# A graph-attention and feed-forward kernel: the first layer ahead of the down projection, the turning back ahead of up in some steps, and the aggregates ahead of the addition

### What does this kernel compute?

```python
def _L0_gnn_ref(h, src, dst, Wq, Wk, Wv, Wo, ln1_g, ln1_b, ln2_g, ln2_b, W1, b1, W2, b2):
    ...
    e = jnp.einsum('ehd,ehd->eh', k[src], q[dst]) / np.sqrt(DK).astype(np.float32)
    ...  # softmax of e over the edges with one dst
    a = jax.ops.segment_sum(attn[:, :, None] * v[src], dst, num_segments=n)
    a = a.reshape(n, DM)
    o = a @ Wo
    x = _layernorm(h + o, ln1_g, ln1_b)
    f = jax.nn.relu(x @ W1 + b1) @ W2 + b2
    return _layernorm(x + f, ln2_g, ln2_b)

def _L0_ffn_ref(x, w_up, w_down):
    ...
    h = _bitlinear(x, w_up)          # x quantised to int8 by row, w to -1, 0, 1
    h = jax.nn.relu(h)
    h = _ste_round_clamp_int8(h)
    return _bitlinear(h, w_down)

x = x + _L0_gnn_ref(_layernorm(x, axis=-1), src, dst, ...)
x = x + _L0_ffn_ref(_layernorm(x, axis=-1)[None], L0_ffn_w_up, L0_ffn_w_down)[0]
```

### Which lines change?

On TensorE `down` moves from the end of a step behind `hidden` of the next one, so that `hidden` of unit t-1 comes before `down` of unit t-4. `rows_back` can come ahead of `up`: it does in the third of the three edge steps and in the steps that drain the pipeline, and stays behind `up` in the others. The broadcast that stood behind `down` now stands ahead of `hidden`. On VectorE `aggregate` moves ahead of `stage_H` in the steps that read no edge result. All instructions and waits stay what they were; one more step of TensorE at the end holds the last `down`.

```diff
--- before.py
+++ after.py
@@ -453,8 +453,8 @@
                 if k is None:
                     run(0, stage_A)
                     gap("stats")
+                    run(0, aggregate, k)
                     run(4, stage_H)
-                    run(0, aggregate, k)
                 else:
                     run(0, stage_A_edge, k)
                     run(0, aggregate, k)
@@ -1050,25 +1050,28 @@
             def min_unit(u):
                 return min(u, UNITS - 1) if isinstance(u, int) else u
 
-            def step(q, par, scores=None, gaps={}):
+            def step(q, par, scores=None, back_first=True, gaps={}):
                 live = live_at(q, par)
                 gap = lambda name: gaps.get(name, nothing)()
                 run = lambda n, stage, *a: stage(*back(q, par, n), *a) if live(n) else None
                 run(1, hidden, scores)
+                run(4, down)
                 gap("z")
                 run(3, transpose_xq)
                 gap("xqT")
+                if back_first:
+                    run(1, rows_back, live(4))
                 run(3, up)
                 gap("up")
-                run(1, rows_back, live(4))
+                if not back_first:
+                    run(1, rows_back, live(4))
                 run(1, ffn)
                 gap("f")
                 run(0, transpose_x, live(3))
                 gap("xT")
                 run(3, transpose_q2)
                 gap("q2T")
-                run(3, down)
-                gap("down")
+                gap("end")
 
             def edge_transpose(i, r):
                 side, b = divmod(r, 2)
@@ -1147,15 +1150,15 @@
                 now = lambda f, *a: nothing if last else lambda: f(i, *a)
                 before = lambda f, *a: lambda: f(i - 1, *a)
                 seq = lambda *fs: lambda: [f() for f in fs]
-                step(*m_step(h, r, 0), gaps={"xqT": before(edge_v, 0), "xT": before(edge_scores, *m_step(h, r, 0)),
+                step(*m_step(h, r, 0), back_first=False, gaps={"xqT": before(edge_v, 0), "xT": before(edge_scores, *m_step(h, r, 0)),
                                              "q2T": before(edge_v, 1)})
                 if isinstance(i, int) and i == 1:
                     weights_done()
-                step(*m_step(h, r, 1), scores=i - 1, gaps={
+                step(*m_step(h, r, 1), scores=i - 1, back_first=False, gaps={
                     "z": seq(now(edge_transpose, 0), now(edge_transpose, 1)),
                     "xqT": seq(now(edge_transpose, 2), now(edge_transpose, 3)),
                     "xT": now(edge_qk, 0, False), "q2T": now(edge_qk, 1, False),
-                    "down": before(edge_broadcast, 0, last)})
+                    "end": before(edge_broadcast, 0, last)})
                 step(*m_step(h, r, 2), scores=i - 1, gaps={
                     "xqT": before(edge_broadcast, 1, last), "up": before(edge_broadcast, 2, last),
                     "f": before(edge_broadcast, 3, last), "xT": now(edge_qk, 2, False), "q2T": now(edge_qk, 3, False)})
@@ -1180,12 +1183,12 @@
             for t in range(NSTEP0, NODE_UNITS - 1):
                 step(*divmod(t, 2))
             NH = NODE_UNITS // 2
-            step(NH - 1, 1, gaps=dict(output_gaps(0, 0), z=lambda: pe.wait_ge(wo_in, 16)))
+            step(NH - 1, 1, back_first=False, gaps=dict(output_gaps(0, 0), z=lambda: pe.wait_ge(wo_in, 16)))
             with pe.Fori(0, F_ITERS) as i:
                 for par in range(2):
-                    step(NH + i, par, gaps=output_gaps(i + par, 1 - par))
-            step(NH + F_ITERS, 0, gaps=output_gaps(F_ITERS, 1))
-            for t in range(UNITS - 1, UNITS + 3):
+                    step(NH + i, par, back_first=False, gaps=output_gaps(i + par, 1 - par))
+            step(NH + F_ITERS, 0, back_first=False, gaps=output_gaps(F_ITERS, 1))
+            for t in range(UNITS - 1, UNITS + 4):
                 step(*divmod(t, 2))
 
 
```

### Where does the old version spend its time?

How to read it: one execution, slowest core, us unless ns; L and a number is a source line. 1 busy time by engine, 2 the same in 40 slices (tenths; PEclk the granted TensorE clock), 3 DMA queues, 4 the chain that set the end, 5 groups by cost and what they waited for, 6 DMA issues and landing times.

```text
span 718.7 us, 11850 instructions
## 1 busy us (share of the span) xinstructions
PE 602.2 (84%) x3238; PEld 434.3 (60%) x3238; DVE 611.5 (85%) x1619; ACT 435.0 (61%) x803; POOL 515.6 (72%) x645
## 2 busy tenths in 40 slices
PE   2599999998898989899889899888469999999520
PEld 1487776776676767668668667666245555555410
DVE  5635899798898998998998999998979999999861
ACT  0226595675775875875856766867456576675630
POOL 7256768778788787787787788687666777777632
PEclk9999998998998998998989999999779999999765
DMA  3722222132132132132232232125123323332101
GB/s 110 223 67 74 73 71 78 59 105 73 59 104 73 60 103 74 58 103 73 73 107 76 87 112 73 58 66 170 60 73 118 132 96 119 117 122 83 60 30 52
DMA packets 27048, 63.33 MB, mean 88 GB/s; under 512 B 6589, under 2 KB 11845, under 8 KB 26958
## 3 DMA queue, kind: packets, MB, share of 16 engines
q0 software_dynamic: 16640, 51.96, 22.5%
q1 hardware_dynamic: 10358, 10.84, 4.8%
HBM read 37.02 MB, written 21.01 MB: 81 GB/s over the span
## 4 chain that ended last, share of the span: by engine, by line
PE 37%; DVE 26%; issue 18%; ACT 9%; POOL 7%; DVEq 1%; DMA 0%; ACTq 0%; POOLq 0%
PE bank L1098 20%; PE bank L1021 4%; DVE sb L386 4%; DVE sb L439 3%; PE bank L1003 3%; DVE sb L376 3%; ACT sb L651 2%; DVE sb L352 2%; DVE sb L362 2%; PE bank L1129 2%; PE bank L1041 2%; PE bank L1116 1%; ACT sb L706 1%; ACT sb L644 1%; PE bank L1030 1%
## 5 line engine op out<-in xcount | busy, mean ns | idle before, releaser
L1098 PE MATMUL bank<-sb 128*128 128x256 f32 x640 | 156.6, 402 | 0.7 <-ACT sb L711 0.7
L1098 PEld LDWEIGHTS bank<-sb 128*128 128x128 f32 x640 | 126.4, 202 | 20.4 <-ACT sb L711 1.1
L847 POOL DMA_INDIRECT sb<-in_x_dram,sb x80 | 88.5, 1106 | 28.4 <-issue 28.0
L856 POOL DMA_INDIRECT out_dram<-sb x80 | 83.4, 1042 | 32.4 <-issue 27.3
L817 POOL TENSOR_TENSOR sb<-sb 128x1024 f32<-128x1024 f32 x40 | 94.3, 2357 | 9.5 <-DVE sb L376 9.5
L644 ACT ACTIVATE sb<-sb 128x512 int16<-128x512 f32 x80 | 60.7, 806 | 66.4 <-POOL sb L833 66.4
L666 ACT ACTIVATE sb<-bank,sb 128x256 f32<-128x256 f32 x160 | 76.9, 561 | 21.1 <-PE bank L1003 20.7
L1021 PE MATMUL bank<-sb 128*96 128x256 f32 x320 | 84.8, 411 | 0.7 <-issue 0.7
L822 POOL TENSOR_TENSOR sb<-sb 128x6 f32<-128x6 f32 x41 | 57.0, 1391 | 39.1 <-DVE sb L407 38.7
L1116 PE MATMUL bank<-sb 128*128 128x256 f32 x320 | 73.9, 384 | 0.0
L1138 PE MATMUL bank<-sb 128*128 128x512 f32 x160 | 73.1, 600 | 0.0
(11 more groups left out here) (188 smaller groups left out, 1212.4 us busy)
## 6 DMA issues: line engine op xcount, KB each, us to landing
sb<-sb SPq DMA_DIRECT2D x10, 512.0 KB, 3.3
sb<-in_x_dram,sb POOLq DMA_INDIRECT x120, 3.5
out_dram<-sb POOLq DMA_INDIRECT x80, 3.0
sb<-in_L_gnn_Wk_dram SPq DMA_DIRECT2D x1, 1024.0 KB, 5.4
sb<-in_L_gnn_Wq_dram SPq DMA_DIRECT2D x1, 1024.0 KB, 5.5
sb<-in_L_gnn_Wv_dram SPq DMA_DIRECT2D x1, 1024.0 KB, 5.4
sb<-in_L_gnn_Wo_dram SPq DMA_DIRECT2D x1, 1024.0 KB, 8.2
sb<-in_dst_dram SPq DMA_DIRECT2D x1, 390.6 KB
```

The lines of the kernel that those rows point to most:

```text
L847: G.indirect_dma_start(xin[par][:, j, :], None, x[:, :], bass.IndirectOffsetOnAxis(ap=rows_i[:, 2 * u + j:2 * u + j + 1], axis=0)).then_in ...
L856: G.indirect_dma_start(out[:, :], bass.IndirectOffsetOnAxis(ap=sct_i[:, 2 * u + j:2 * u + j + 1], axis=0), res[par][:, j, :], None, bounds ...
L1098: last = T.matmul(EB[m % 2][:, side * ROWS:(side + 1) * ROWS], w[:, k, m * P:(m + 1) * P], hT[:, side, k, :], start=(k == 0), stop=(k == K ...
```

### How long did it take before?

| | |
|---|---|
| median of 3 runs | 715.39 us (715.02 to 717.27) |
| profiled execution: its own time, its span | 720.47 us, 718.7 us |
| TensorE busy | 602.2 us (84%) |
| VectorE busy | 611.5 us (85%) |
| ScalarE busy | 435.0 us (61%) |
| GpSimd busy | 515.6 us (72%) |
| mean granted clock of TensorE | 0.926 |
| chain that ended last | TensorE 37%, VectorE 26%, issue 18%, ScalarE 9%, GpSimd 7% |

### What was expected?

VectorE and TensorE were taken to end the edge stage's waits in turns, with VectorE nearly always busy in the output stage. Edge, output and drain gave 715.4 - 1 - 1 - 0.5 = 712.9, near 713 us; range 705 to 721 us.

### What happened to the run time?

Run time went up by 2.4%.

The changed kernel takes 735.1 us (731.6 to 737.9, four runs) where the kernel before takes 715.6 us (715.0 to 717.3): 1.0239 times, with a 95% interval of 1.020 to 1.028. It is slower, and 735.1 us lies outside the forecast range of 705 to 721 us. The two profiled executions lie closer together (spans of 718.7 and 729.9 us) than the medians do.

What follows compares the result with a forecast made beforehand.

Steps and rivals of the forecast that it cites:

- -0.1 us in every three steps of the edge stage: Edge stage: 1.4 us lost by late down, less 1.2 us in the third step and 0.3 us; -1 us over the stage.
- -1 us in the output stage: Output stage: VectorE busy 77.13 of 80 us, at most 0.46 us a step; 0.1 us taken for each of ten steps.
- -0.5 us in the drain: Steps that drain the pipeline: turning back fills a wait for an eviction, about -0.5 us.
- The first layer fills TensorE's wait for the subtraction: Edge stage: the 1.97 us layer fills TensorE's 2.3 us wait; most is returned as a later wait, 0.3 us per three steps kept.
- The late down costs 1.4 us per three steps: Edge stage, where TensorE is late: down and addition come 1.97 us later, partly filled by aggregates; loss about 1.4 us.
- The aggregates fill 0.5 us of VectorE's wait: Edge stage, where VectorE already waited 2.86 us for down: the aggregates, some 0.5 us, now fill part of the wait.
- The third step shortens by 1.2 us: Edge stage: turning back, 1.18 us, fits the 1.24 us wait ahead of up; aggregates precede the addition; 1.2 us saved.
- The strongest way to the other side that the prediction named: Edge stage on VectorE's path: third step returns nothing, ten late additions at 1.4 us; 726 us, or 720 us if half count.

### Why was the prediction wrong?

The forecast was 713 us, slightly faster, from a balance of small terms: -0.1 us in every three steps of the edge stage, -1 us in the output stage and -0.5 us in the drain. Measured were 735.1 us against 715.6 us, 2.4% slower.

The main cause: TensorE hands over to VectorE through down. In the edge stage of the kernel before, down started 0.1 us behind VectorE's subtraction at the entry to the second of each three steps, 0.4 to 1.0 us behind it at the entry to the third, and 1.2 to 4.1 us behind it at the entry to the first. Putting the first layer, 1.9 us, ahead of down delays the addition at the last two, and VectorE is idle for only 0.3 to 0.8 us from there to the next subtraction (in both kernels), so little of it can be made up. With TensorE's order alone, and the aggregates where they were, the kernel was 1.024 times as long as before, as much as with the whole change, and VectorE's wait for down grew from 19.4 to 51.7 us. With down put back ahead of the first layer only at the entry to the first of each three steps, it was 1.007 times as long. With down late there and nothing else changed, it was 1.012 times, though a good part of that stood in a neighbouring step with a lower granted clock.

Step by step:

- **The first layer fills TensorE's wait for the subtraction, worth 0.3 us per three steps.** This held. The wait is nearly gone (29.1 us before, 4.4 us after), and it was worth as little as said: the step into the second took 16.46 us instead of 16.55 us with TensorE's order alone. There VectorE is busy for nearly the whole step, and the time from its subtraction to its next addition stays 1.12 us.
- **The late down costs 1.4 us per three steps, at the entry to the first step.** Right in mechanism, too small in size, and it left a handover out. With TensorE's order alone the stretch from subtraction to addition grew by 2.4 us there, and by 1.3 us at the entry to the third step, which the forecast had not looked at. In the kernel before, down had ended there 0.8 us ahead of the addition (315.20 and 316.00 us). A slack of 0.8 us does not cover the first layer of 1.9 us, ahead of which that handover now also has a broadcast of 0.5 us. The two steps together grew by 3.0 us.
- **The aggregates fill 0.5 us of VectorE's wait.** This failed. The first operation behind them (L335 in the profile, 128x2, SBUF to SBUF) lasts until GpSimd's long addition of 2.36 us ends, and that addition starts 0.2 to 1.4 us behind the subtraction in the edge steps. Where the addition from the banks stood in between, it ran through at 0.74 us for each half and most of GpSimd's time was over. Now the small operation takes a mean of 1176 ns instead of 514, 26.5 us more in 40 calls. The forecast had read a case of 1.53 us in the kernel before as something that the earlier place would cure, without asking what had started the collision. Moving the aggregates alone made the kernel 1.012 times as long. The Trainium skill says in "SBUF — State Buffer", section "Who interferes with whom", that VectorE and GpSimd share a pair of ports, and that an operation of VectorE in a two-port mode, which one of L335's kind (`tensor_scalar`) can enter, contends for it: whoever comes first holds it for the whole instruction. The trace agrees: L335 ended at 337.37 us, GpSimd's at 337.34 us. Which mode L335 ran in no run shows. By the same section an operation of VectorE with two SBUF inputs contends with a GpSimd instruction that reads SBUF, and one with at most one SBUF input outside the two-port modes does not. The traces agree here too: one with two SBUF inputs took 2.48 us instead of 0.74 us when the long addition was moved under it, and the addition with one input in a bank kept its 0.74 us.
- **The third step shortens by 1.2 us, because turning back fills the wait ahead of up and the aggregates escape GpSimd.** This failed. The aggregates did not escape: the stretched case of 1.53 us moved ahead of the addition and took 2.05 us there. From the addition to the next subtraction the third step of the changed kernel became 1.9 us shorter (14.9 to 12.9 us), but the stretch ahead of that addition became 2.0 us longer (1.75 to 3.75 us). Turning back did move into the wait, but the second layer behind it waits for VectorE's low part of the hidden layer: 1.34 us in one case with TensorE's order alone, where the kernel before waited 0.25 us. What TensorE saved there it waited for later. From the addition at the entry to the third step to the next subtraction, 14.9 us before, 14.2 us were taken with TensorE's order alone: 0.7 us shorter at most. How much of that is clock isn't known.
- **Output stage -1 us, drain -0.5 us.** A step of the output stage took 12.94 us in both, as VectorE is busy in 77 of 80 us of it and its time from subtraction to addition (3.57 us) covers a down that is 1.4 us later. The drain became about a microsecond shorter. Both are small, as forecast.

The strongest way to the other side that the prediction named, late additions on VectorE's path and nothing back from the third step, is what happened, with 726 us given to it. Its sum had one late handover in three instead of two, 1.4 us for it where 2.4 us were measured, and no cost for the aggregates.

The two losses overlap. In the changed kernel VectorE's wait for down is only 21.4 us, hardly more than the 19.4 us before, which would clear TensorE's order of nearly all blame; the time is spent in the stretched operation instead. Only with each part taken away by itself do both show. Into the second and third step the changed kernel's stretch from subtraction to addition (2.54 and 3.75 us) is to the hundredth that of the aggregates moved alone, and the late down hides behind it. Into the first step the stretched operation is free, as down comes later still: 5.74 us, against 3.90 us with the aggregates moved alone and 5.87 us with TensorE's order alone.

TensorE's clock may add something. The mean granted clock went from 0.926 to 0.915. In the edge stage it fell mostly in third steps. In the profiled execution of the kernel before, two of the seven ran at full clock and took 15.5 and 15.8 us, and five at a mean of 0.82 or 0.83 took 19.1 to 19.8 us; in the changed kernel's all seven were clocked down. By the mean clocks and spans, an estimate, TensorE lost 53 us of full-speed time before and 62 us after. How much of these 9 us reached the kernel's time wasn't tried. Nor was turning back ahead of up run by itself, so the 0.7% that stayed with down mended at one handover is shown only to lie in the rest of TensorE's order. The likeliest part, argued from the timeline and not tried alone, is the late down into the third step, where that step was 1.4 us longer than in the kernel before.

### What carries over to other kernels?

- Before an independent product is put ahead of one that another engine waits for, look at each handover by itself: who comes last, and by how much. If the slack is smaller than what goes in, the rest is a delay, and it counts where the waiting engine has hardly a gap until the next handover. Here 1.9 us went into a slack of 0.8 us at one handover, and ahead of an addition that already waited at the other.
- A small SBUF operation of VectorE that starts beside a long SBUF operation of GpSimd can last until that one ends. In this kernel a VectorE operation that reads a bank was the better one to have over the start of GpSimd's long addition, with the small ones behind it.
- Idle time that is filled is not time gained. A wait that one part of a change creates can be covered by one that another part creates, and the waits of the whole then accuse neither; undo the parts one at a time.

### What did the runs show of the hardware?

- A VectorE operation on 128x2 numbers (L335) took 168 ns alone and up to 2128 ns beside a GpSimd addition of 128x1024. In the changed kernel 37 of 40 started within that addition, and all of them ended 0.02 to 0.10 us behind its end. Of the operations that started within it in the kernel before, the additions with one of two inputs in a bank (33) and the statistics with a single input in SBUF (14) kept their time, 0.74 and 0.68 us each.
- Swapping two neighbouring groups of GpSimd, its long addition and the scaling of the rows, made the kernel before 7.4% slower, the largest effect in this study, with no instruction added: VectorE's busy time grew by 54.9 us and the span by 53.4 us. In the changed kernel the same swap cost about 3.3%.
- TensorE's clock fell to half (1.2 instead of 2.4 GHz) for some 7 us in most third steps of the kernel before, and such a step took 3.7 us longer (19.4 against 15.7 us in one and the same execution). Not all of that need be the clock: with the aggregates moved alone, third steps at a mean of 0.79 to 0.81 took 16.3 to 17.7 us. Windows of the kernel before (length, busy PE, PEld, DVE, ACT, POOL, clock, DMA share, GB/s):

```profile
307.00:312.00 5.00, 5.00 (x26) 4.06 (x25) 4.76 (x17) 4.75 (x12) 3.78 (x5) 1.00 0.58 200
...
318.00:320.00 2.00, 0.76 (x9) 0.34 (x7) 2.00 (x4) 1.82 (x3) 1.80 (x2) 1.00 0.00 0
...
324.00:325.00 1.00, 1.00 (x4) 0.69 (x4) 0.90 (x5) 0.00 (x0) 0.69 (x2) 0.50 0.51 180
...
330.00:335.00 5.00, 5.00 (x24) 3.64 (x23) 2.21 (x4) 2.59 (x5) 4.70 (x7) 1.00 0.01 0
```

  Ahead of the fall, at 321.5 us, TensorE had been busy without a gap, then for 0.76 of 2 us, then again without a gap for about a microsecond. The products of 324 us run at half clock, those from 330 us on at full clock again. The mean clock of an execution doesn't foretell its time here: the kernel before took 715.5 us at a mean of 0.922 and 720.2 us at 0.926.
